# A decoder layer with experts: token rows scattered to per-expert places during attention, expert tiles loaded as blocks, results scattered to the tokens' own rows

**Trace summary.** The page is one execution under the profiler, slowest core; times in us unless marked ns, Lnnn a source line. Parts: engine busy times, 40 slices in busy tenths (PEclk is TensorE's granted clock), DMA queues, the critical chain, the costliest instruction groups (busy, mean ns, idle before and its releaser), DMA issues. The chain is left out here.

```text
span 5840.9 us, 126834 instructions
## 1 busy us (share of the span) xinstructions
PE 5141.3 (88%) x35657; PEld 4134.3 (71%) x35657; DVE 4328.7 (74%) x21105; ACT 3414.6 (58%) x13128; POOL 2681.8 (46%) x2725
## 2 busy tenths in 40 slices
PE   7999999999999999999999999999479997777400
PEld 6888888888888888888888888887368875555300
DVE  5888888888888888888888888888564434444576
ACT  4667666676767666676767666677334443333222
POOL 3334343434334343434334343434345547777676
PEclk9999999999999999999999999999799999999855
DMA  2000000000000000000000000000155567767666
GB/s 83 22 20 19 21 19 20 18 23 18 21 21 19 20 19 22 18 21 18 23 20 19 21 19 20 18 23 16 62 191 156 159 180 203 206 200 205 191 204 191
DMA packets 355924, 404.51 MB, mean 69 GB/s; under 512 B 63283, under 2 KB 309046, under 8 KB 354742
## 3 DMA queue, kind: packets, MB, share of 16 engines
q1 hardware_dynamic: 263782, 229.82, 12.3%
q0 software_dynamic: 68864, 143.50, 9.6%
q10 hardware_dynamic: 22608, 23.08, 1.1%
HBM read 265.88 MB, written 130.29 MB: 68 GB/s over the span
## 5 line engine op out<-in xcount | busy, mean ns | idle before, releaser
L519 POOL DMA_INDIRECT list_d<-token,place x512 | 505.1, 986 | 1137.5 <-DVE place L846 1019.7
L487 POOL TENSOR_TENSOR yTl<-yT,yTh 128x256 fp32r<-128x256 f32 x512 | 406.9, 795 | 1038.9 <-DVE yTh L898 1036.1
L682 ACT ACTIVATE prob<-prob,negmax 128x128 f32<-128x128 f32 x2048 | 798.8, 394 | 119.5 <-DVE negmax L750 119.3
L682 ACT ACTIVATE xprob<-xprob,xnegmax 128x128 f32<-128x128 f32 x2048 | 793.5, 393 | 4.0 <-DVE xnegmax L750 4.0
L700 ACT COPY probT<-bank 128x512 f32<-128x512 f32 x512 | 300.7, 587 | 739.5 <-PE bank L631 739.5
L1098 POOL DMA_INDIRECT xg<-x_d,who x576 | 546.2, 948 | 386.3 <-DVE who L1279 310.4
L1167 PE MATMUL bank<-moe,xgT 128*128 x2304 | 623.2, 395 | 13.0 <-DMA moe<-g 13.0
L1291 DVE COPY y<-bank 128x256 f32<-128x256 f32 x576 | 244.5, 425 | 499.8 <-PE bank L1183 479.6
L613 PE MATMUL bank<-kD,qT 128*128 128x256 f32 x2048 | 578.7, 405 | 0.0
L760 DVE TENSOR_TENSOR prob<-prob,inv 128x512 f32<-128x512 f32 x512 | 513.4, 1003 | 17.6
L623 PE MATMUL bank<-xkD,xqT 128*128 128x512 f32 x1024 | 523.9, 593 | 2.6 <-DVE xnegmax L750 2.6
(11 more groups left out here) (230 smaller groups left out, 15058.7 us busy)
## 6 DMA issues: line engine op xcount, KB each, us to landing
y_d<-y SPq DMA_DIRECT2D x576, 128.0 KB
xT_s<-xT SPq DMA_DIRECT2D x128, 128.0 KB, 2.6
x<-x SPq DMA_DIRECT2D x128, 128.0 KB, 2.0
cT<-cT SPq DMA_DIRECT2D x128, 128.0 KB, 2.0
x_d<-x SPq DMA_DIRECT2D x128, 128.0 KB, 2.0
x2c<-x_d SPq DMA_DIRECT2D x128, 128.0 KB
acc_d<-acc SPq DMA_DIRECT2D x128, 128.0 KB
sum<-acc_d SPq DMA_DIRECT2D x128, 128.0 KB, 3.0
```

The costliest lines, as they stand in the source:

```text
L487: nc.gpsimd.tensor_tensor(yT_p[1][:, c, :], yT[:, c, :], yT_p[0][:, c, :].bitcast(F32), ALU.subtract).then_inc(y_split, 1)
L519: nc.gpsimd.indirect_dma_start(list_d[:, :], bass.IndirectOffsetOnAxis(ap=place[p][:, j:j + 1].bitcast(U32), axis=0), token[p][:, :], None ...
L682: last = nc.scalar.activation(dst[:, h, :], dst[:, h, :], ACT.Exp, bias=src_bias[:, h:h + 1], scale=-1.0, accum_out=acc[:, h:h + 1])
```

**Starting point.**

- median of 3 runs: 5841.25 us (5839.8 to 5842.11)
- the profiled execution: 5842.59 us, span 5840.9 us
- TensorE busy: 5141.3 us (88%)
- VectorE busy: 4328.7 us (74%)
- ScalarE busy: 3414.6 us (58%)
- GpSimd busy: 2681.8 us (46%)
- DMA: 404.51 MB, mean 69 GB/s

**Reference program.**

```python
# x (128, 128, 256) f32, ctx (128, 128, 256), mask (128, 128, 128): 16,384 tokens of 256
x = _layernorm(x + attention(x))                  # 16 heads of 64, causal
x = _layernorm(x + cross_attention(x, ctx, mask)) # 16 heads of 16
x = _layernorm(x + ffn(x))

# ffn: two groups of 32 experts (256 -> 128 -> 256), two experts for each token in each
def _moe_group(x2, router_w, wg, wu, wd, top_k):
    scores = softmax(x2 @ router_w)
    expert_weights, expert_indices = lax.top_k(scores, top_k)
    flat_e = expert_indices.reshape(-1)
    flat_w = expert_weights.reshape(-1)
    flat_t = jnp.repeat(jnp.arange(T), top_k)
    order = jnp.argsort(flat_e)
    tok = flat_t[order]
    xs = x2[tok]
    gate, up = ragged_dot(xs, wg, group_sizes), ragged_dot(xs, wu, group_sizes)
    ys = ragged_dot(silu(gate) * up, wd, group_sizes)
    return zeros_like(x2).at[tok].add(ys * flat_w[order][:, None])
out = (_moe_group(0) * 2 + _moe_group(1) * 2) / 4
```

**Change tried.** In the attention stage GpSimd now scatters, for each batch, the normalised rows themselves: four slots (two experts in two groups) times two halves of 128 columns, so eight indirect DMAs more than before. The four that write the lists stay, and write a code (token times 4 plus slot) in place of the token number. The rows have three buffers in place of two. The place of `place_tokens` in the iteration is unchanged. In the expert stage SyncE loads each tile as two blocks of 128 rows of 512 bytes and one block of 128 codes, from a row number that it reads from a table; the lists are no longer gathered and turned. GpSimd scatters each result tile by its codes to the rows (token, slot) of `y_d`; rows of a tile that belong to another go to spare rows. The combine of the first group and the third stage then read `y_d` by plain block DMAs, and the third stage moves four batches with one DMA, four deep for the loads.

```diff
     def place_tokens(t):
         if t.live(4):
             if t.among(4, 1):
-                pool.wait_ge(list_clear, 16 * (NE // SLOTS))
+                pool.wait_ge(list_clear, 16 * CLEARS)
             pool.wait_ge(place_ready, t.item(4) + 1)
-            p = t.two(4)
+            pool.wait_ge(x2_ready, t.item(4) + 1)
+            b = t.item(4)
+            p = b % 3
+            for j in range(SLOTS):
+                for k in range(KC):
+                    nc.gpsimd.indirect_dma_start(
+                        xs_d[j // TOPK][k][:, :], bass.IndirectOffsetOnAxis(ap=place[p][:, j:j + 1].bitcast(U32), axis=0),
+                        x2[b % 3][:, k * P:(k + 1) * P], None).then_inc(placed[p], 16)
             for j in range(SLOTS):
                 nc.gpsimd.indirect_dma_start(
-                    list_d[:, :], bass.IndirectOffsetOnAxis(ap=place[p][:, j:j + 1].bitcast(U32), axis=0),
-                    token[p][:, :], None).then_inc(placed[p], 16)
+                    list_d[j // TOPK][:, :], bass.IndirectOffsetOnAxis(ap=place[p][:, j:j + 1].bitcast(U32), axis=0),
+                    code[:, b, j:j + 1], None).then_inc(placed[p], 16)
...
 # second stage, SyncE
+                        if t.live(0):
+                            n = t.item(0)
+                            if n in NEXT_LOAD:
+                                load_next(sp, NEXT_LOAD[n])
+                            q = n % NX
+                            sp.reg_load(rows[q], firsts[0:1, n:n + 1])
+                            wait(sp, xgt_made, n - NX + 1)
+                            row = sp.snap(rows[q], min_val=0, max_val=E * N - P)
+                            for k in range(KC):
+                                sp.dma_start(xg_s[q][:, k * P:(k + 1) * P], xs_d[g[0]][k][bass.ds(row, P), :]).then_inc(xg_in[q], 16)
+                            wait(sp, to_ready, n - NX + 1)
+                            sp.dma_start(who[q][:, :], list_d[g[0]][bass.ds(row, P), :]).then_inc(xg_in[q], 16)
-                        if t.live(3):
-                            sp.wait_ge(y_in, t.item(3) + 1)
-                            sp.dma_start(y_d[g[3]][bass.ds((t.item(3) - g[3] * TILES) * P, P), :], y_s[t.slot(3)][:, :]).then_inc(y_out[t.slot(3)], 16)
...
+                            sp.dma_start(rows0[p][:, :, :].rearrange("p j d -> p (j d)"),
+                                         y_of_token[b.item(0) * P:(b.item(0) + 1) * P, 0:TOPK * D]).then_inc(rows0_in[p], 16)
...
 # second stage, GpSimd
-                        if t.live(0):
-                            q = t.slot(0)
-                            pool.wait_ge(who_ready, t.item(0) + 1)
-                            wait(pool, xgt_made, t.item(NQ) + 1)
-                            nc.gpsimd.indirect_dma_start(
-                                xg_s[q][:, :], None, x2_d[:, :],
-                                bass.IndirectOffsetOnAxis(ap=who[q][:, :].bitcast(U32), axis=0)).then_inc(xg_in[q], 16)
-                        if b and b.live(1):
-                            p = b.slot(1)
...
-                            for j in range(TOPK):
-                                nc.gpsimd.indirect_dma_start(
-                                    rows0[p][:, j, :], None, y_d[0][:, :],
-                                    bass.IndirectOffsetOnAxis(ap=want0[p][:, j:j + 1].bitcast(U32), axis=0)).then_inc(rows0_in[p], 16)
+                        if t.live(3):
+                            n, q = t.item(3), t.slot(3)
+                            pool.wait_ge(to_ready, n + 1)
+                            pool.wait_ge(y_in, n + 1)
                             nc.gpsimd.indirect_dma_start(
+                                y_d[:, :], bass.IndirectOffsetOnAxis(ap=to[q][:, :].bitcast(U32), axis=0),
+                                y_s[q][:, :], None).then_inc(y_out[q], 16)
...
 # third stage, SyncE; the eight gathers of GpSimd are gone
+                    for n in range(QUADS):
+                        h = n % DEPTH
+                        wait(sp, rows_used, (n - DEPTH + 1) * QUAD)
+                        sp.dma_start(rows1[h][:, :, :], of_quad(y_of_token[:, TOPK * D:SLOTS * D], n)).then_inc(rows_in[h], 16)
+                        sp.dma_start(sum0[h][:, :, :], of_quad(acc_d, n)).then_inc(sum0_in[h], 16)
```

More of the change, by code:

```diff
@@ L167, in decoder_layer @@
     PACK = 4
+    SPARE = 4
     TA = -(-NT // (P * PACK)) * PACK
     x2_d = nc.dram_tensor("x2_d", (N, D), F32).ap()
-    list_d = nc.dram_tensor("list_d", (NE * N, 1), I32).ap()
-    y_d = [nc.dram_tensor(f"y{g}_d", (TILES * P, D), F32).ap() for g in range(NGRP)]
+    list_d = [nc.dram_tensor(f"list{g}_d", (E * N, 1), I32).ap() for g in range(NGRP)]
+    xs_d = [[nc.dram_tensor(f"xs{g}{k}_d", (E * N, P), F32).ap() for k in range(KC)] for g in range(NGRP)]
+    y_d = nc.dram_tensor("y_d", (N * SLOTS + SPARE * P, D), F32).ap()
+    y_of_token = y_d[0:N * SLOTS, :].rearrange("(t s) d -> t (s d)", s=SLOTS)
     acc_d = nc.dram_tensor("acc_d", (N, D), F32).ap()
     tab_d = nc.dram_tensor("tab_d", (P * TA // PACK,), I32).ap()
+    spans_d = nc.dram_tensor("spans_d", (3, P * TA), I32).ap()
     keep = ExitStack()
@@ L284, in decoder_layer @@
             x1b = [sb(f"x1b_{p}", [P, D]) for p in (0, 1)]
-            x2 = [sb(f"x2_{p}", [P, D]) for p in (0, 1)]
+            x2 = [sb(f"x2_{p}", [P, D]) for p in range(3)]
             x1T, x2T = sb("x1T", [P, KC, P]), sb("x2T", [P, KC, P])
@@ L294, in decoder_layer @@
             hot_rank = hot
-            list_row = sb("list_row", [P, SLOTS])
-            place = [sb(f"place{p}", [P, SLOTS], I32) for p in (0, 1)]
-            token = [sb(f"token{p}", [P, 1], I32) for p in (0, 1)]
+            list_row, rank_b = sb("list_row", [P, SLOTS]), sb("rank_b", [P, SLOTS])
+            place = [sb(f"place{p}", [P, SLOTS], I32) for p in range(3)]
             S, XS, T, XT, PV, JB = banks[0], banks[1], banks[2], banks[3], banks[4], banks[5:8]
@@ L306, in decoder_layer @@
             x_in, cT_in, mask_in = ([sem(f"{n}_in{p}") for p in (0, 1)] for n in ("x", "cT", "mask"))
-            x2_out = [sem(f"x2_out{p}") for p in (0, 1)]
-            placed = [sem(f"placed{p}") for p in (0, 1)]
+            x2_out = [sem(f"x2_out{p}") for p in range(3)]
+            placed = [sem(f"placed{p}") for p in range(3)]
             scores, xscores = sem("scores"), sem("xscores")
@@ L413, in _ @@
                     stage(3, wo)
[L415 to L418, removed]
+                    sp.wait_ge(consts, 2)
+                    for g in range(NGRP):
+                        sp.dma_start(list_d[g].rearrange("(e n) o -> e (n o)", n=N)[:, 0:P], nobody[:, :]).then_inc(list_clear, 16)
+                        for k in range(KC):
+                            sp.dma_start(xs_d[g][k].rearrange("(e n) d -> n e d", n=N)[0:P, :, :], blank[:, :, :].broadcast_to([P, E, P])).then_inc(list_clear, 16)
                     def iteration(t):
@@ L436, in iteration @@
                             sp.wait_ge(x2_ready, t.item(3) + 1)
-                            sp.dma_start(x2_d[bass.ds(t.item(3) * P, P), :], x2[t.two(3)][:, :]).then_inc(x2_out[t.two(3)], 16)
+                            sp.dma_start(x2_d[bass.ds(t.item(3) * P, P), :], x2[t.item(3) % 3][:, :]).then_inc(x2_out[t.item(3) % 3], 16)
                     pipeline(sp, iteration)
-                    for p in (0, 1):
-                        sp.wait_ge(x2_out[p], 16 * (NB // 2))
+                    for p in range(3):
+                        sp.wait_ge(x2_out[p], 16 * ((NB + 2 - p) // 3))
                 @block.gpsimd
                 def _(pool):
-                    nc.gpsimd.memset(zeros, 0).then_inc(consts, 1)
+                    nc.gpsimd.iota(nobody[:, :], pattern=[[1, P]], base=0, channel_multiplier=0).then_inc(consts, 1)
+                    nc.gpsimd.memset(blank[:, :, :], 0.0).then_inc(consts, 1)
                     nc.gpsimd.memset(ident[:, :], 0.0).then_inc(consts, 1)
@@ L974, in decoder_layer @@
             ends = [sb(f"ends{i}", [P, NGRP, E]) for i in (0, 1)]
-            first_row = sb("first_row", [P, NE])
             passed = sb("passed", [P, NGRP, TA, E])
             passed_n = sb("passed_n", [P, NGRP, TA, E])
-            tile_e, tile_j, tile_l = (sb(n, [P, NGRP, TA]) for n in ("tile_e", "tile_j", "tile_l"))
+            tile_e, tile_j, tile_r = (sb(n, [P, NGRP, TA]) for n in ("tile_e", "tile_j", "tile_r"))
+            tile_l = sb("tile_l", [P, NGRP, 3, TA])
+            mix3 = [sb(f"mix3{i}", [P, 3, TA]) for i in (0, 1)]
             tile_w = sb("tile_w", [P, TA])
             mix = [sb(f"mix{i}", [P, TA]) for i in range(3)]
-            list_no = sb("list_no", [P, TA], I32)
+            change, most = sb("change", [P, NGRP, E]), sb("most", [P, NGRP, E])
+            passed_c = sb("passed_c", [P, NGRP, TA, E])
+            tile_c = sb("tile_c", [P, NGRP, TA])
             packs = [sb(f"packs{i}", [P, TA // PACK]) for i in (0, 1)]
@@ L984, in decoder_layer @@
             tabs = sb("tabs", [1, P * TA // PACK], I32)
```

(115 more changed lines are left out.)

174 lines of the change are left out of this document (65 added, 109 removed).

**After the run.** The changed kernel takes 7297.49 us (median of 8 runs, 7290.33 to 7311.39) against 5840.52 us before (8 runs, 5835.43 to 5845.53): the ratio is 1.25, 95% interval 1.2486 to 1.2513. The profiled execution has a span of 7296.3 us, 1455.4 us more than before. TensorE is busy 5467.3 us (75% of the span, 88% before), GpSimd 3163.3 us (43%, 46% before). GpSimd is again busy less than half of the time, and yet it is what the kernel waits for.

What follows compares the result with a forecast made beforehand. Attention was taken as bound by TensorE, with GpSimd's order on its path. From 5841 us, adding 1,020 (waits) and 130 (clock), less 120 (experts) and 90 (third stage), gave about 6,780 us, range 6,520 to 7,020.

Steps and rivals of the forecast that it cites:

- GpSimd's order: Attention: extra scatters stand ahead of the two subtractions that TensorE's output projection waits for, adding 9.7 to 10 us.
- The wait: Attention: TensorE stalls about 8 us in each iteration after 1.7 us of slack, about 1,020 us over 128 iterations.
- The clock behind the wait: Attention: each pause may lower TensorE's clock for the work behind it, estimated at 1 us per iteration, 130 us.
- The expert stage: Second half: one GpSimd scatter per tile leaves TensorE or DMA as limit, about 2.1 us per tile, 120 us less.
- The third stage: Without GpSimd's gathers, VectorE and DMA set about 8 us for four batches in place of 10.8, 90 us less.
- The other side: Attention: extra scatters hide in GpSimd's idle time, only gains stay, about 5,630 us; faster by over 0.2% had chance 0.03.

Runs made afterwards that it cites:

- run 263: No label: "that run", then 263 us saved; the changed kernel with 64 more matmuls in TensorE's wait each iteration, 7034.9 us.

**Why the prediction was wrong.**

The direction, and the mechanism of the loss in attention, were forecast; the time was not. The forecast was 6,780 us with an upper bound of 7,020 us, and 7,297 us was measured. Attention lost 181 us more than forecast (1,331 in place of 1,150 us from the first to the last scatter), the start lost 55 us that the forecast did not have, and the stage of the experts became 165 us longer where 120 us less were forecast, a miss of 285 us. Less 6 us at the end of attention, these make the 517 us to within 2 us.

**Main cause, forecast: GpSimd's order.** In attention GpSimd issues twelve indirect DMAs for each batch in place of four, 1.26 us apart, and only behind them the two subtractions that TensorE's output projection waits for. With the same twelve scatters issued two steps of the pipeline later, behind those subtractions, the kernel took 5917.7 us in place of 7297.5 us: 1,380 us of the loss are the place in the program, not the work. The converse agrees: with eight scatters added to the kernel before, and nothing else, it took 7117.6 us in place of 5834.8 us.

**The wait, nearly right.** The prediction was 8 us in each iteration, from eight scatters less a slack of 1.7 us, and 1,020 us in all. Measured: 8.7 us for each wait and 1,081 us in all. The prediction took 1.2 us from one scatter to the next, but it is 1.26 us, in the trace before as well, which makes 10.1 us for eight. And in every second iteration GpSimd has one more subtraction, of 1.3 us, between the two: four waits in a row were 7.9, 9.1, 8.7 and 9.1 us.

**The clock behind the wait, too small.** The prediction added 1 us per iteration, an estimate. The granted clock falls from 1.00 to 0.50 while TensorE waits and is back only when the projection is nearly over; it takes 5.1 us in place of 2.9 us. With the wait filled by matmuls of no use an iteration took 40.3 us in place of 42.7 us, and the kernel 263 us less. The term was about 2.4 us, not 1 us, and by that run 263 us in all, not 130 us. The row that the estimate rested on, a mean clock of 0.93 over 300 us with many short gaps, says little about one long gap. What the clock does to the work behind such a gap has to be asked for apart from the gap. The Trainium skill, "TensorE: Matmul & The Clock Gate", section "HAM oscillation — how this bites in real kernels", describes a loop whose waits throttle TensorE, so that each next burst of matmuls starts at the lower clock. The trace agrees, with 0.50 in the wait and 0.76 in the 4 us after the projection's first half.

Together: forecast 1,020 + 130 = 1,150 us, measured 1,331 us from the first to the last scatter. Of these 1,081 us are the waits, which leaves 250 us for the clock and for what no run isolates: with only the eight scatters added to the kernel before, the same stretch grew by 1,283 us, 48 us less.

**The start, left out.** The changed kernel clears its row buffers with 8 MB of writes in pieces of 512 bytes, issued by SyncE ahead of the second load of the inputs. That load is issued at 70 us in place of 34 us and takes 18.6 us to issue, and the first scatter comes 55 us later. Those DMAs are part of the change, and the prediction did not price them. The scatters are not the reason: with eight scatters added to the kernel before, without this clearing, the first scatter stayed at 188.3 us (188.8 before). That it is the clearing is read from the timeline; no run took it away.

**The expert stage, wrong in sign.** This step failed outright: the prediction took 120 us off, since GpSimd's two gathers for each tile had set the pace (2.6 us), and with one scatter TensorE or the DMA engines would set it at about 2.1 us. Measured: 2.9 us with the combine of the first group (the second half of the stage), and the stage became 165 us longer. The work had gone to SyncE, which issues nine DMAs for two tiles (two blocks of rows and one of codes for each tile, three for the combine) at 0.3 to 0.5 us apiece, with a register load for each tile: 5.8 us for two tiles on average, of which only 0.5 us were waits for other engines. With the combine's three DMAs and the waits before them in ScalarE's program instead, on top of the moved scatters, a tile took 2.04 us and the kernel 5694.2 us in place of 5917.7 us. The same transfers then filled the DMA engines to 0.88 instead of 0.65. So the 2.1 us of the forecast are real, but only with the issuing spread over two engines. The prediction looked at TensorE, GpSimd and the DMA engines, and at no time counted what one engine has to issue for a tile. The Trainium skill, "DMA: Bandwidth & Descriptors", section "Issuing engines are not separate DMA queues", says that starting DMAs from several engines saves only the time that it takes to initiate them, usually small beside the DMA itself. Here the first half of that is what happened, and the second is not: this time, with the few waits that moved along with it, was 223.5 us of the kernel.

**The third stage, right.** Forecast 90 us less, as block loads replace GpSimd's gathers; measured 89.7 us less (254.4 us in place of 344.1 us), with VectorE busy 91% of it and GpSimd not at all. No run took this stage apart.

**The other side.** The rival that the prediction named, that the eight scatters hide in GpSimd's idle time, gave 5,630 us. They do hide once they stand elsewhere, though with the longer start and the slower tiles that made 5,918 us. With the tile loads relieved as well, 5,694 us is 64 us from that figure.

**What to carry to other kernels.**

An engine that is busy less than half of the time can still be the one all wait for: before work is added to it, find in the timeline what stands behind that place in its program, who waits for it, and how much slack there is. If the slack is less than the new work, move the work behind the last thing that another engine needs; here that was worth 1,380 us without removing an instruction. Where transfers move from one engine to another, count the issues for each item on the engine that receives them; at 0.3 to 0.5 us each it can become the limit while every busy share in the profile looks low.

**What was not expected of the hardware.**

- One wait of 8 us in an iteration of 42 us is enough to bring TensorE's clock down each time. The granted clock is 0.88 as a mean over attention, and filling the wait with 64 useless matmuls made the kernel 263 us faster.
- A scatter of 128 rows of 512 bytes costs GpSimd as much as one of 128 single numbers: 0.96 us and the next one 1.26 us later, in both cases. The cost was that of the instruction, not of the bytes.
- An iteration with all twelve scatters behind the subtractions takes 31.62 us, less than the 32.06 us of the kernel before with four ahead of them. Where those 0.4 us come from was not isolated.
